# Six of eight memory heads computed densely instead of five, with the gathered heads weighted on ScalarE and added up on GpSimd

## The chip, the core and the metric

The kernel runs on one core of a Trainium2 chip. The core has five engines that work side by side and meet only through semaphores: TensorE (PE in the rows; PEld is its weight load), VectorE (DVE), ScalarE (ACT), GpSimd (POOL) and SyncE (SP), which issues DMAs. The metric is the device time of one launch in microseconds (us), the median of three runs.

## The reference, cut to what matters

The program is a small audio tower over 128 clips of 256 steps and 64 channels: a strided convolution with a norm, a small attention, a memory layer, another attention and a mixture of experts. The change is in the memory layer alone. For each token and each of 8 heads it takes 16 rows of a table of 4096 keys and values and sums them with softmax weights:

```python
scores, idx = jax.lax.top_k(sim, 16)                      # two sides, 64 subkeys each
index = idx[0][..., :, None] + 64 * idx[1][..., None, :]  # 256 candidates
score = scores[0][..., :, None] + scores[1][..., None, :]
final_scores, pk_idx = jax.lax.top_k(score, 16)
final_scores = softmax(final_scores)
ind = take_along_axis(index, pk_idx) + 4096 * head
k = einsum('bnhk,bnhkd->bnhd', final_scores, keys_table[ind])
v = einsum('bnhk,bnhkd->bnhd', final_scores, values_table[ind])
attn = softmax(where(causal, einsum('bihd,bjhd->bhij', q, k), -max))
out = einsum('bhij,bjhd->bhid', attn, v) @ Wo
```

## The kernel before, in words

Work goes in 64 pairs of clips (`PAIRS`), 2 x 128 tokens each. A token's sum over 16 rows is made in one of two ways.

**Gathered heads** (`GATHERED = 3`, so 6 head sums per pair). VectorE selects the 16 positions, GpSimd issues 16 indirect DMAs per head sum (`gather`, line 654), each of which brings one row of 128 numbers to each of 128 tokens, into one of `RING = 3` buffers `gath`. VectorE then weights and adds the 16 rows (`weigh`, lines 930 to 950): 4 products, 12 multiply-adds, and two adds at the end, the last into `kv`.

**Dense heads** (`DENSE = 5`). Here nothing is gathered. The whole table of the head, 4096 rows, is read as 32 chunks of 128 rows, and each chunk is multiplied with a weight for every row and token, nearly all of them zero. One chunk is one **beat**, so a pair has `BEATS` = 5 x 32 = 160 beats. Two beats go together:
- `ranks` (line 1414): two matmuls into a bank `p_s`, from `mov`;
- `penalty` (ACT, line 1169): a pass over the bank's 512 columns;
- `exponents` (line 1423): two more matmuls into the same bank;
- `exponent` (ACT, line 1174): exp of the bank into the weights `ew`;
- `product` (line 1436): table chunk by weights in float32, added up in `p_d`. One such product stands as two PE rows in the profile, so two beats have four.

There are three banks `p_s`, so TensorE can be at most three pairs of beats ahead of ScalarE, and the product of a chunk comes `LAG = 9` beats after its ranks. Ahead of each dense head TensorE and ScalarE prepare `mov` (`prepare`: VectorE lines 915 and 922, TensorE lines 1378, 1388 and 1397, ScalarE lines 1158 and 1160), and behind it the sum is emptied (line 1180), transposed (1443) and kept (1188).

**All else** of a pair (the convolution and first norm in `front`, `select`, the attentions and experts in `back`, the `tail`) is written as steps of little work. What sets their order is a table of due beats: each step yields the beat at which it is due (`FRONT`, `BACK`, `at_select`, `at_prep`, `at_weigh`), and `interleave` merges the steps of several pairs in the order of those beats into each engine's program. The order is fixed when the program is built; at run time each engine follows its own list and waits on semaphores. `spread` lays the steps of `BACK` evenly from beat 16 to beat `BEATS - 5`, so more beats mean more dense work between two steps. GpSimd holds each gather back until TensorE has done a given number of products.

Of the kernel before, what the change touches and what calls it, by code (L numbers as in the profile page):

```python
# [13 lines left out]
ALU = mybir.AluOpType  # L14
# [10 lines left out]
TOPK = 16  # L25
# [11 lines left out]
DENSE = 5  # L37
# [21 lines left out]
RING = 3  # L59
# [84 lines left out]
GATHER_STEP = BEATS / (2 * GATHERED * TOPK)  # L144
GATHER_AT = -TOPK * GATHER_STEP
LANES = 4
# [7 lines left out]
def at_weigh(m):  # L154

    return at_gather(m + 1, 0) + 6


def at_gather(m, k):

    return GATHER_AT + GATHER_STEP * (TOPK * m + k)

# [79 lines left out]
def build(nc, x, rows, conv_m, attn_w_src, wqpk_t, keys_t, wq, table, wo, wqkv, wout, wr, w1, b1_t, w2, dense_t, out):  # L242
# [206 lines left out]
    gathered = [[sem(f"gathered{p}_{m}") for m in range(2 * GATHERED)] for p in range(2)]  # L449
    summed = sem("summed")  # L450
# [117 lines left out]
    def _(pool):  # L568
# [89 lines left out]

        interleave(gather(Pair(0, 0, 0)))
        with pool.Fori(0, PAIRS // 2 - 1) as it:  # L660
            for q in range(2):
                interleave(gather(Pair(2 * it + q + 1, it + q, 1 - q)))
        interleave(gather(Pair(PAIRS - 1, (PAIRS - 1) // 2, 1)))

    @block.vector
    def _(dve):
# [263 lines left out]
        def weigh(pair):  # L930
            for m in range(2 * GATHERED):
                p, h = divmod(m, GATHERED)
                rows = gath[:, (2 * GATHERED * pair.par + m) % RING, :, :]
                share = kv_w[pair.par][:, HEADS * p + h, :]
                yield at_weigh(m)
                dve.wait_ge(gathered[pair.par][m], 16 * TOPK * pair.half + 16 * TOPK)
                for k in range(LANES):
                    V.tensor_scalar(rows[:, k, :], rows[:, k, :], share[:, k:k + 1], None, ALU.mult)  # L938
                V_sync()
                for first in range(LANES, TOPK, LANES):  # L940
                    yield at_weigh(m) + first / LANES
                    for k in range(LANES):
                        V.scalar_tensor_tensor(rows[:, k, :], rows[:, first + k, :], share[:, first + k:first + k + 1],  # L943
                                               rows[:, k, :], ALU.mult, ALU.add)
                    V_sync()
                yield at_weigh(m) + TOPK / LANES
                V.tensor_tensor(rows[:, 0:2, :], rows[:, 0:2, :], rows[:, 2:4, :], ALU.add)
                V_sync()
# [144 lines left out]
    def _(act):  # L1093
# [88 lines left out]
        def keep_dense(pair, d):  # L1182
            if d == 0:
                act.wait_ge(kv_w_ready, pair.n + 1)
# [466 lines left out]
```

## Time and profile before

| what | value |
|---|---|
| median of 3 runs | 11336.68 us (11332.49 to 11344.7) |
| profiled execution, its own time | 11344.7 us |
| its span, first to last instruction | 11343.0 us |
| TensorE busy | 10198.0 us, 90% |
| VectorE busy | 8728.9 us, 77% |
| ScalarE busy | 7603.9 us, 67% |
| GpSimd busy | 6186.2 us, 55% |
| mean granted TensorE clock | 0.980 |

Busy time is the time in which an engine has at least one instruction under way. Instructions of one engine overlap: a matmul shown as 0.38 us can be followed by the next 0.22 us after its start. Where an engine works without a pause, the distance between starts is therefore what an instruction costs, and the duration shown is longer.

### The profile page before, as it was taken

To read this page: it belongs to the slowest core of one execution; us is meant where nothing else is said; L and a number is where in the kernel's file an instruction comes from. 1 tells how busy PE (TensorE), PEld (TensorE's weight loads), DVE (VectorE), ACT (ScalarE), POOL (GpSimd) and SP (SyncE) were. 2 spreads that over 40 slices of the span, in tenths; PEclk is the share of its full clock that TensorE was granted. 3 is DMA by queue.
4 is the path that set the end of the run, shared out by engine and by line. 5 is a ranking of instruction groups with operands and counts; after the bars stand their busy time and mean duration, and the time that the engine had idled before them with its cause. 6 is when DMAs were issued, how large, how long until landed. Compare 5 with 4: busy or idle time off the path is not lost.

```text
span 11343.0 us, 281179 instructions
## 1 busy us (share of the span) xinstructions
PE 10198.0 (90%) x72608; PEld 8003.0 (71%) x72608; DVE 8728.9 (77%) x41793; ACT 7603.9 (67%) x17491; POOL 6186.2 (55%) x6186
## 2 busy tenths in 40 slices
PE   5998989989999899999998999999999989989998
PEld 4777767777777677777777777777777777777776
DVE  7877778778777787787777877777778778777783
ACT  4666666666666666666666666666666666666665
POOL 5555555555555555555555555555555555555553
PEclk9999999999999999999999999999999999999998
DMA  2333333333333333333333333333333333333332
GB/s 77 100 99 98 100 97 100 100 97 101 99 99 101 97 101 98 99 100 98 99 99 99 100 98 99 99 99 98 99 100 99 99 99 99 99 99 98 99 99 69
DMA packets 603820, 1108.58 MB, mean 98 GB/s; under 512 B 158672, under 2 KB 175568, under 8 KB 602192
## 3 DMA queue, kind: packets, MB, share of 16 engines
q1 hardware_dynamic: 405328, 686.35, 19.0%
q0 software_dynamic: 196608, 403.05, 14.2%
q8 instruction: 714, 11.70, 0.4%
q14 instruction: 882, 7.23, 0.2%
q10 hardware_dynamic: 288, 0.27, 0.0%
HBM read 1084.90 MB, written 4.19 MB: 96 GB/s over the span
## 4 chain that ended last, share of the span: by engine, by line
PE 54%; DVE 19%; ACT 15%; issue 7%; DVEq 4%; ACTq 1%; POOL 0%; DMA 0%; POOLq 0%
PE p_d L1436 20%; PE p_s L1414 6%; PE p_g L1378 5%; PE p_s L1423 5%; ACT ew L1174 4%; ACT p_s L1169 3%; DVE gath L943 3%; PE p_f L1362 2%; ACT prob L1242 2%; PE p_x L1585 2%; PE p_x L1521 2%; PE p_x L1578 2%; DVE rank_hot L915 1%; PE p_x L1507 1%; PE p_x L1514 1%
## 5 line engine op out<-in xcount | busy, mean ns | idle before, releaser
L654 POOL DMA_INDIRECT gath<-in_table,idx x6144 | 6161.9, 1003 | 5033.8 <-PE p_d L1436 3894.5
L1436 PE MATMUL p_d<-ew,tab 128*128 128x256 f32 x20480 | 5715.2, 390 | 11.5 <-ACT dense_t_sb L1180 4.2
L1169 ACT ACTIVATE p_s<-p_s 128x512 f32<-128x512 f32 x5120 | 3053.4, 596 | 2677.1 <-PE p_s L1414 2638.4
L1436 PEld LDWEIGHTS p_d<-ew,tab 128*128 128x128 f32 x20480 | 3411.4, 193 | 377.3 <-issue 46.5
L1174 ACT ACTIVATE ew<-p_s 128x512 f32<-128x512 f32 x5120 | 3077.0, 601 | 151.1 <-PE p_s L1423 149.6
L1423 PE MATMUL p_s<-mov,piece_sel 128*128 128x256 f16 x10240 | 1966.1, 274 | 284.8 <-ACT p_s L1169 275.0
L1414 PE MATMUL p_s<-mov,rank_sel 128*128 128x256 f16 x10240 | 1972.7, 275 | 47.2 <-issue 38.2
L1414 PEld LDWEIGHTS p_s<-mov,rank_sel 128*128 128x128 f16 x10240 | 966.1, 100 | 830.7 <-issue 279.4
L943 DVE SCALAR_TENSOR_TENSOR gath<-gath,kv_w 128x128 f32<-128x128 f32 x4608 | 1310.4, 346 | 64.2
L1423 PEld LDWEIGHTS p_s<-mov,piece_sel 128*128 128x128 f16 x10240 | 956.8, 98 | 533.2 <-issue 397.9
L915 DVE TENSOR_TENSOR rank_hot<-iota_k,rank_key 128x2048 f16<-128x2048 f16 x640 | 777.2, 1223 | 84.7 <-issue 72.1
L1378 PEld LDWEIGHTS p_g<-ident_rank,rank_hot 128*128 128x128 f16 x10240 | 675.6, 103 | 174.2 <-issue 96.6
L1378 PE MATMUL p_g<-ident_rank,rank_hot 128*128 128x128 f16 x10240 | 731.2, 229 | 50.0 <-ACT kv L1188 45.6
L755 DVE MAX8 top<-sim 128x8 f32<-128x64 f32 x2048 | 291.6, 212 | 569.1 <-ACT sim L1144 568.0
L922 DVE TENSOR_TENSOR rank_hot<-rank_hot,rank_val 128x1024 f16<-128x1024 f16 x640 | 424.3, 688 | 29.4 <-issue 0.9
L763 DVE FIND_INDEX8 top_i<-top,sim 128x8 uint32<-128x64 f32 x2048 | 410.1, 219 | 0.0
L785 DVE FIND_INDEX8 top_i<-top,sim 128x8 uint32<-128x64 f32 x2048 | 407.4, 219 | 2.3 <-issue 0.3
L938 DVE TENSOR_SCALAR gath<-gath,kv_w 128x128 f32<-128x128 f32 x1536 | 340.1, 291 | 83.3 <-DMA gath<-in_table,idx 68.3
L771 DVE MATCH_REPLACE8 sim<-top,sim 128x64 f32<-128x64 f32 x2048 | 403.0, 208 | 0.0
L1242 ACT ACTIVATE prob<-p_x,neg_max 128x128 f32<-128x128 f32 x1024 | 385.6, 409 | 13.5 <-DVE neg_max L962 13.5
L1160 ACT CAST mov<-p_g 128x512 f16<-128x512 f32 x640 | 391.4, 611 | 1.4 <-PE p_g L1388 0.8
L1362 PE MATMUL p_f<-score_w,xh_t 64*128 64x512 f32 x512 | 290.1, 647 | 32.4 <-ACT xh_t L1140 30.0
(238 smaller groups left out, 12024.7 us busy)
## 6 DMA issues: line engine op xcount, KB each, us to landing
tab<-in_dense_t SPq DMA_DIRECT2D x2560, 256.0 KB
gath<-in_table,idx POOLq DMA_INDIRECT x6144
xin<-in_x SPq DMA_DIRECT2D x64, 128.0 KB, 2.2
out<-h_out SPq DMA_DIRECT2D x64, 64.0 KB
row_consts<-in_rows SPq DMA_DIRECT2D x1, 548.0 KB, 4.5
w_sb<-in_w SPq DMA_DIRECT2D x1, 512.0 KB, 6.2
w_sb<-in_w ACTq DMA_DIRECT2D x1, 256.0 KB, 4.8
gath<-in_wqpk_t SPq DMA_DIRECT2D x1, 256.0 KB, 5.7
```

Of the source, the lines that this page charges most:

```text
L654: G.indirect_dma_start(out=gath[:, slot, k, :], out_offset=None, in_=table[:, :], in_offset=bass.IndirectOffsetOnAxis(ap=idx[pair.par][:, ...
L915: V.tensor_tensor(hots[p].rearrange("t r s c i -> t (r s) c i"), iota_k[:, :].rearrange("t (c i) -> t c i", i=2)[:, None, :, :].to_broadca ...
L922: V.tensor_tensor(hots[p][:, :, 0, :, :], hots[p][:, :, 0, :, :], rank_val[:, DENSE * p + d, :, None, :].to_broadcast([T, TOPK, SUBKEYS // ...
L943: V.scalar_tensor_tensor(rows[:, k, :], rows[:, first + k, :], share[:, first + k:first + k + 1], rows[:, k, :], ALU.mult, ALU.add)
L1169: A.activation(bank[:, :], bank[:, :], ACT.Relu, scale=-STEEP).then_inc(penalty_ready, 1)
L1174: A.activation(ew[:, slot:slot + 2, :].rearrange("m c t -> m (c t)"), p_s[u % PS_RING][:, :], ACT.Exp, scale=-1.0).then_inc(weights_ready, 1)
L1242: last = A.activation(prob[:, a, hp, :], px[:, a, T * hp:T * hp + T], ACT.Exp, bias=neg_max[:, h:h + 1], accum_out=row_sum[:, a, hp:hp + 1])
L1362: M(p_f[:, :], xh2_t[pair.par][lanes(p), :], score_w[lanes(p), 512 * s:512 * s + 512], start=True, stop=True).then_inc(sim_mm, 1)
L1378: last = M(p_g[:, T * p:T * p + T], rank_hot[p][:, r, :, :].rearrange("t s i -> t (s i)"), ident_rank[:, r, :], start=(r == 0), stop=(r == ...
L1414: last = M(p_s[u % PS_RING][:, 2 * T * i:2 * T * i + 2 * T], rank_sel[:, k + i, :], mov[mov_slot(d)][:, 0, :], start=(i == 0), stop=False, ...
L1423: last = M(p_s[u % PS_RING][:, 2 * T * i:2 * T * i + 2 * T], piece_sel[:, k + i, :], mov[mov_slot(d)][:, MAP_OF[layout], :], start=False, ...
L1436: M(p_d[:, 0:2 * T], tab[:, u % TAB_RING, i, :], ew[:, c % EW_RING, :], start=(k == 0), stop=(k == CHUNKS - 1)).then_inc(product_done, 1)
```

## The change

Six heads are dense and two are gathered. A pair then has 192 beats and 4 gathered head sums, with 64 indirect DMAs for 96. The weighting of gathered rows leaves VectorE: ScalarE makes 16 scaled copies per head sum, two at a time, and GpSimd adds the rows up, 8 + 4 + 2 + 1 rows at a time, near the end of the pair. `gath` has 4 buffers instead of 3, one per head sum of a pair. The due beats of gathers and weighting are laid out anew, and a wait for the weights moves from `keep_dense` to the first weighting. The core of the diff:

```diff
-DENSE = 5
+DENSE = 6
-RING = 3
+RING = 4
-GATHER_STEP = BEATS / (2 * GATHERED * TOPK)
-GATHER_AT = -TOPK * GATHER_STEP
-LANES = 4
+SUMS_AT = SELECT_END + 0.5
+GATHER_AT = SUMS_AT + 7 - BEATS
+GATHER_STEP = (BEATS - 28) / (2 * GATHERED * TOPK)
-def at_weigh(m):
-    return at_gather(m + 1, 0) + 6
+def at_weigh(m, part):
+    return at_gather(m + 1, 0) + 5 + 0.72 * TOPK * GATHER_STEP * part / 4
+def at_add(m):
+    return SUMS_AT + 7.5 * m
...
     @block.gpsimd
+        def add_up(pair, m):
+            p, h = divmod(m, GATHERED)
+            slot = (2 * GATHERED * pair.par + m) % RING
+            head = 2 * GATHERED * pair.n + m
+            hold(pool, scaled, head + 1)
+            for i, half in enumerate((8, 4, 2)):
+                if i > 0:
+                    hold(pool, halved, 3 * head + i)
+                G.tensor_tensor(gath[:, slot, 0:half, :], gath[:, slot, 0:half, :], gath[:, slot, half:2 * half, :],
+                                ALU.add).then_inc(halved, 1)
+            hold(pool, halved, 3 * head + 3)
+            G.tensor_tensor(kv[pair.par][:, p, :, h, :], gath[:, slot, 0, :].rearrange("t (s c) -> t s c", s=2),
+                            gath[:, slot, 1, :].rearrange("t (s c) -> t s c", s=2), ALU.add).then_inc(summed, 1)
+        def sums(pair):
+            for m in range(2 * GATHERED):
+                yield at_add(m) - BEATS
+                beat = BEATS * pair.n + int(at_add(m)) - LAG
+                hold(pool, product_done, beat)
+                add_up(pair, m)
...
     @block.vector
-        def weigh(pair):
-            for m in range(2 * GATHERED):
...
-                dve.wait_ge(gathered[pair.par][m], 16 * TOPK * pair.half + 16 * TOPK)
-                for k in range(LANES):
-                    V.tensor_scalar(rows[:, k, :], rows[:, k, :], share[:, k:k + 1], None, ALU.mult)
...
     @block.scalar
         def keep_dense(pair, d):
-            if d == 0:
-                act.wait_ge(kv_w_ready, pair.n + 1)
...
+        def weigh(pair):
+            for m in range(2 * GATHERED):
+                p, h = divmod(m, GATHERED)
+                slot = (2 * GATHERED * pair.par + m) % RING
+                for part in range(8):
+                    yield at_weigh(m, part / 2)
+                    if m == 0 and part == 0:
+                        act.wait_ge(kv_w_ready, pair.n + 1)
+                    if part == 0:
+                        act.wait_ge(gathered[pair.par][m], 16 * TOPK * pair.half + 16 * TOPK)
+                    for k in range(2 * part, 2 * part + 2):
+                        last = A.activation(gath[:, slot, k, :], gath[:, slot, k, :], ACT.Copy,
+                                            scale=kv_w[pair.par][:, HEADS * p + h, k:k + 1])
+                last.then_inc(scaled, 1)
...
     @block.tensor
-            last_user = u - PS_RING if u >= PS_RING else max(k for k in range(TWOS) if k % PS_RING == u) - TWOS
-            if positive(TWOS * pair.n + last_user + 1):
-                hold(pe, weights_ready, TWOS * pair.n + last_user + 1)
+            if positive(TWOS * pair.n + u - PS_RING + 1):
+                hold(pe, weights_ready, TWOS * pair.n + u - PS_RING + 1)
```

What it does to the lists of instructions is shown at three places.

ScalarE in the first softmax of `back`, before (L1169 and L1174 are penalty and exponent of a pair of beats, L1242 the softmax's exp):

```order
L1242 ACTIVATE prob,row_sum<-p_x,neg_max 128x128 x2
L1169 ACTIVATE p_s<-p_s 128x512
L1174 ACTIVATE ew<-p_s 128x512
L1169 ACTIVATE p_s<-p_s 128x512
L1174 ACTIVATE ew<-p_s 128x512
L1242 ACTIVATE prob,row_sum<-p_x,neg_max 128x128 x2
L1169 ACTIVATE p_s<-p_s 128x512
L1174 ACTIVATE ew<-p_s 128x512
L1242 ACTIVATE prob,row_sum<-p_x,neg_max 128x128 x2
L1169 ACTIVATE p_s<-p_s 128x512
L1174 ACTIVATE ew<-p_s 128x512
L1242 ACTIVATE prob,row_sum<-p_x,neg_max 128x128 x2
```

and the same stretch in the change, where L1179, L1184 and L1262 are those lines and L1232 is the weighting:

```order
L1262 ACTIVATE prob,row_sum<-p_x,neg_max 128x128 x2
L1179 ACTIVATE p_s<-p_s 128x512
L1184 ACTIVATE ew<-p_s 128x512
L1232 ACTIVATE gath<-gath,kv_w 128x128 x2
L1262 ACTIVATE prob,row_sum<-p_x,neg_max 128x128 x2
L1179 ACTIVATE p_s<-p_s 128x512
L1184 ACTIVATE ew<-p_s 128x512
L1262 ACTIVATE prob,row_sum<-p_x,neg_max 128x128 x2
L1232 ACTIVATE gath<-gath,kv_w 128x128 x2
L1179 ACTIVATE p_s<-p_s 128x512
L1184 ACTIVATE ew<-p_s 128x512
L1262 ACTIVATE prob,row_sum<-p_x,neg_max 128x128 x2
```

Penalty and exponent stand as before; between them parts of two scaled copies have come in.

VectorE in the selection of the next pair, before (L938, L943, L947 and L949 are the weighting, L970 a step of the attention, L915 the preparation of a dense head):

```order
L767 TENSOR_SCALAR pieces<-below 128x10x32
L938 TENSOR_SCALAR gath<-gath,kv_w 128x128 x4
L771 MATCH_REPLACE sim<-top,sim 128x64 x4
L943 SCALAR_TENSOR_TENSOR gath<-gath,kv_w 128x128 x8
L771 MATCH_REPLACE sim<-top,sim 128x64 x4
L943 SCALAR_TENSOR_TENSOR gath<-gath,kv_w 128x128 x4
L970 TENSOR_TENSOR k_t<-p_x,row_inv 128x512
L913 REGISTER_ALU
L915 TENSOR_TENSOR rank_hot<-iota_k,rank_key 128x2048
L774 SCALAR_TENSOR_TENSOR pieces<-below,pieces 128x10x32
L947 TENSOR_TENSOR gath<-gath 128x256
L949 TENSOR_TENSOR kv<-gath 128x2x64
```

and in the change (L799, L803, L806 are L767, L771, L774):

```order
L980 TENSOR_TENSOR k_t<-p_x,row_inv 128x512
L790 TENSOR_TENSOR below<-sim,top 128x384
L795 MAX_INDEX top_i<-top,sim 128x8 x8
L799 TENSOR_SCALAR pieces<-below 128x12x32
L971 REGISTER_ALU
L972 TENSOR_REDUCE neg_max<-p_x 128x8
L803 MATCH_REPLACE sim<-top,sim 128x64 x8
L806 SCALAR_TENSOR_TENSOR pieces<-below,pieces 128x12x32
L812 MAX top<-sim 128x8 x8
```

The weighting is gone from between the steps; `pieces` is 12 x 32 wide instead of 10 x 32.

GpSimd at the end of a pair in the change (L675 and L678 add up one head sum, L661 is a gather of the next pair):

```order
L675 TENSOR_TENSOR gath<-gath 128x1024
L520 ISA
L675 TENSOR_TENSOR gath<-gath 128x512
L520 REGISTER_ALU
L675 TENSOR_TENSOR gath<-gath 128x256
L520 REGISTER_ALU
L678 TENSOR_TENSOR kv<-gath 128x2x64
L520 ISA x3
L661 DMA gath<-in_table,idx 128x128
```

The first gather of the next pair stands behind the first head sum's additions; in the program before, GpSimd had gathers only.

## Rows read from the trace of the kernel before

**Rows 1.** The page, part 1: busy us, share of the span, instructions of each engine.
```profile
PE 10198.0 (90%) x72608; PEld 8003.0 (71%) x72608; DVE 8728.9 (77%) x41793; ACT 7603.9 (67%) x17491; POOL 6186.2 (55%) x6186
```

**Rows 2.** Windows, matmuls of line 1414 alone, between two boundaries: length, PE and weight-load busy.
```profile
140.40:11096.80 10956.40, 1941.64 (x10080) 950.54 (x10080) 0.98 0.34 99
```

**Rows 3.** Windows: length, PE, weight-load, DVE, ACT, POOL busy, clock, DMA share, GB/s.
```profile
140.40:11096.80 10956.40, 9964.03 (x71165) 7816.95 (x71165) 8564.86 (x41037) 7453.61 (x17119) 6061.28 (x6045) 0.98 0.34 99
5014.42:5019.72 5.30, 5.30 (x33) 4.15 (x32) 5.07 (x36) 5.30 (x20) 3.97 (x5) 1.00 0.46 131
5111.44:5117.42 5.98, 5.81 (x41) 4.42 (x40) 5.37 (x19) 5.70 (x14) 4.10 (x5) 1.00 0.43 132
```

**Rows 4.** Timeline of PE, two dense beats: start, us, operation, count.
```profile
5682.42 0.38 PE L1414 MATMUL p_s<-mov,rank_sel 128*128 128x256 f16 x2
...
5682.85 1.03 PE L1436 MATMUL p_d<-ew,tab 128*128 128x256 f32 x4
5683.72 0.38 PE L1414 MATMUL p_s<-mov,rank_sel 128*128 128x256 f16 x2
```

**Rows 5.** Timeline of ACT in a softmax stretch: start, us, operation.
```profile
5013.53 0.58 ACT L1169 ACTIVATE p_s<-p_s 128x512 f32<-128x512 f32 x1 [0.22 <-PE p_s L1414]
5014.02 0.59 ACT L1174 ACTIVATE ew<-p_s 128x512 f32<-128x512 f32 x1
5014.50 0.37 ACT L1242 ACTIVATE prob<-p_x,neg_max 128x128 f32<-128x128 f32 x1
5014.75 0.21 ACT L1242 ACTIVATION_READ_ACCUMULATOR prob<-p_x,neg_max 128x1 f32 x1
5014.84 0.38 ACT L1242 ACTIVATE prob<-p_x,neg_max 128x128 f32<-128x128 f32 x1
```

**Rows 6.** Timeline of PE where a head is prepared: start, us, operation, count.
```profile
5032.49 1.06 PE L1378 MATMUL p_g<-ident_rank,rank_hot 128*128 128x128 f16 x16
5033.39 0.38 PE L1414 MATMUL p_s<-mov,rank_sel 128*128 128x256 f16 x2
...
5110.73 0.39 PE L1388 MATMUL p_g<-ident_h,pieces 128*128 128x128 f16 x4
5110.95 0.65 PE L1436 MATMUL p_d<-ew,tab 128*128 128x256 f32 x2
...
5112.64 0.41 PE L1397 MATMUL p_g<-ident_h,pieces 128*64 128x128 f16 x8 [0.17 <-ACT mov L1160]
5112.98 0.70 PE L1436 MATMUL p_d<-ew,tab 128*128 128x256 f32 x2
```

**Rows 7.** Groups of DVE: count, busy us, mean ns, idle before.
```profile
L943 DVE SCALAR_TENSOR_TENSOR gath<-gath,kv_w 128x128 f32<-128x128 f32 x4608 | 1310.4, 346 | 64.2
L915 DVE TENSOR_TENSOR rank_hot<-iota_k,rank_key 128x2048 f16<-128x2048 f16 x640 | 777.2, 1223 | 84.7 <-issue 72.1
...
L938 DVE TENSOR_SCALAR gath<-gath,kv_w 128x128 f32<-128x128 f32 x1536 | 340.1, 291 | 83.3 <-DMA gath<-in_table,idx 68.3
...
L1076 DVE TENSOR_TENSOR k_t<-k_t,w_full 128x1024 f32<-128x1024 f32 x64 | 78.4, 1225 | 5.9
```

**Rows 8.** Groups of ACT: the scaled copy of 128 elements.
```profile
L1188 ACT ACTIVATE kv<-p_g,fin_r 128x128 f32<-128x128 f32 x640 | 201.5, 376 | 0.7 <-PE p_g L1443 0.7
```

**Rows 9.** Groups of POOL: the gathers, and its longest pass over 1024 elements.
```profile
L654 POOL DMA_INDIRECT gath<-in_table,idx x6144 | 6161.9, 1003 | 5033.8 <-PE p_d L1436 3894.5 <-issue 1050.6 <-DVE idx L871 88.6
...
L617 POOL TENSOR_SCALAR_AFFINE_SELECT rank_sel<-rank_sel 64x1024 f16<-64x1024 f16 x4 | 4.9, 1258 | 0.1
```

**Rows 10.** Waits of PE: who waited for whom, us in total, times, longest.
```profile
PE p_s L1423 <- ACT p_s L1169: 275.0, 315, 2.4
PE p_x L1559 <- DVE prob_t L1001: 129.3, 63, 2.3
PE p_g L1443 <- ACT mov L1158: 126.5, 192, 1.0
PE p_x L1554 <- DVE l_a L996: 105.4, 63, 1.7
```

More of the change, by code:

```diff
@@ L449, in build @@
     gathered = [[sem(f"gathered{p}_{m}") for m in range(2 * GATHERED)] for p in range(2)]
+    scaled = sem("scaled")
+    halved = sem("halved")
     summed = sem("summed")
@@ L661, in _ @@
             for q in range(2):
-                interleave(gather(Pair(2 * it + q + 1, it + q, 1 - q)))
-        interleave(gather(Pair(PAIRS - 1, (PAIRS - 1) // 2, 1)))
+                own = Pair(2 * it + q + 1, it + q, 1 - q)
+                interleave(sums(Pair(2 * it + q, it, q)), gather(own))
+        last = Pair(PAIRS - 1, (PAIRS - 1) // 2, 1)
+        interleave(sums(Pair(PAIRS - 2, (PAIRS - 2) // 2, 0)), gather(last))
+        interleave(sums(last))
     @block.vector
@@ L928, in prep @@
                 yield from prepare(pair, d)
-        def weigh(pair):
-            for m in range(2 * GATHERED):
[L932 to L935, printed above, removed]
-                dve.wait_ge(gathered[pair.par][m], 16 * TOPK * pair.half + 16 * TOPK)
-                for k in range(LANES):
-                    V.tensor_scalar(rows[:, k, :], rows[:, k, :], share[:, k:k + 1], None, ALU.mult)
[L939 to L948, printed above, removed]
-                V.tensor_tensor(kv[pair.par][:, p, :, h, :], rows[:, 0, :].rearrange("t (s c) -> t s c", s=2),
-                                rows[:, 1, :].rearrange("t (s c) -> t s c", s=2), ALU.add).then_inc(summed, 1)
         def nothing(pair):
@@ L1089, in _ @@
         V_sync()
-        over_pairs(dve, front, select, prep, nothing, back, weigh, nothing, nothing)
+        over_pairs(dve, front, select, prep, nothing, back, nothing, nothing, nothing)
     @block.scalar
@@ L1211, in tail @@
             keep_dense(pair, DENSE - 1)
-        def nothing(pair):
-            return iter(())
+        def weigh(pair):
[12 more added lines that the diff above has]
+                last.then_inc(scaled, 1)
         def sums(pair):
@@ L1294, in back @@
             A.preload_act_table_set("natural_log_exp_and_others")
-        over_pairs(act, front, select, prep, tail, back, nothing, sums, dense)
+        over_pairs(act, front, select, prep, tail, back, weigh, sums, dense)
     @block.tensor
```

## The prediction

> **What bounds the kernel now.** I read the busy shares first. TensorE is busy 90% of the span, VectorE 77%, ScalarE 67%, GpSimd 55% [rows 1]. The reader is to see that TensorE is nearly full and that the others have room, so the first question is what the change adds to TensorE.
>
> Next comes the length of a pair, from the windows. From the first rank matmul of the first pair to that of the last there are 10956.4 us with 10080 rank matmuls of line 1414 [rows 2], 160 for each of 63 pairs, so a pair lasts 173.9 us. In that stretch TensorE is busy 9964.0 us, 158.2 us per pair, and idle 15.8 us; VectorE is busy 135.9, ScalarE 118.3 and GpSimd 96.2 us per pair [rows 3].
>
> Then the timeline of TensorE where only dense work stands. Two ranks start at 5682.42, the products at 5682.85, the next ranks at 5683.72 [rows 4]. Two beats cost 1.30 us and leave no gap: TensorE is at its limit there, and ScalarE, which needs 0.49 us for a penalty and 0.48 us for an exponent by the distance of starts [rows 5], 0.97 us in all, is not. 80 pairs of beats make 104.0 us of the 173.9. The other 69.9 us are preparation, `front`, `select`, `back` and all waits. A stretch of 8 beats takes 5.30 us while ScalarE is busy for all of it, and another with two small preparation steps 5.98 us [rows 3]; the floor is 4 x 1.30 = 5.20 us.
>
> The list of waits shows that TensorE's idle time has many owners: 275.0 us on ScalarE's penalty, 126.5 us on ScalarE's copy of `mov`, 129.3 and 105.4 us on two steps of VectorE [rows 10], which is 4.3, 2.0, 2.0 and 1.6 us per pair.
>
> **The change part by part**, per pair of clips.
>
> *One more dense head on TensorE.* 16 pairs of beats at 1.30 us are 20.8 us [rows 4]. Its preparation: 32 matmuls of line 1378, where 16 take 5033.39 - 5032.49 = 0.90 us, so 1.8 us; line 1388 takes 5110.95 - 5110.73 = 0.22 us, line 1397 5112.98 - 5112.64 = 0.34 us [rows 6]; the two transposes of line 1443 I put at 0.2 us, an estimate from the 0.22 us of line 1388. The sum is 23.4 us. Nothing hides it, because no beat is skipped and the engine has no pause in such a stretch. Nothing is taken from TensorE by the change, since gathered heads cost it nothing.
>
> *Looseness of the added beats.* The window of 5.98 us has 8 beats (5.20) and the two small steps (0.56), so 0.2 us are lost in 8 beats, 0.9 us in 32. From the waits, the mean loss per head is 275.0 / 320 = 0.9 us on the penalty and 126.5 / 320 = 0.4 us on `mov` [rows 10]. These overlap. I take 1.5 us, with bounds 0 and 3.
>
> *Weighting on ScalarE.* 64 copies of 128 x 128 with a scale per token. The trace has the same shape from PSUM, line 1188, mean 376 ns [rows 8]; the softmax's exp of that shape has 0.25 us from its start to the next [rows 5]. The price is 16.0 to 24.1 us; I take the lower end, since copies stand in twos and starts count. The new head adds 16 x 0.97 = 15.5 us and about 2 us of copies, an estimate of three fills, one emptying and two kept halves at 0.25 to 0.49 us each. ScalarE goes from 118 to about 152 us per pair of some 200, so on the average it stays below TensorE. It matters where it stands close: in the softmax stretch of the order, 4 exps in twos become, with the beats between, 5 x 0.97 + 8 x 0.34 = 7.6 us for 10 beats in which dense work alone takes TensorE 6.5 us. Three parts of weighting add 3 x 0.50 = 1.5 us there. Elsewhere a pair of beats leaves 0.33 us on ScalarE, a part of 0.50 us comes every 3.7 beats (0.27 us per two beats), so it just fits until a fill comes too. I take 2.5 us of new waits for TensorE. The lower end is 0, all of it covered; the upper end is the whole of what ScalarE gets, 33.5 us instead of 23.4.
>
> *VectorE.* It loses lines 938 and 943, (340.1 + 1310.4) / 64 = 25.8 us [rows 7], and their two closing adds; it gains two passes of 1.22 us of line 915 [rows 7] and two at most as long, under 4.9 us. VectorE is not what sets the pace, so these 21 us are not gained. Only its steps that TensorE waits for can gain: 2.0 + 1.6 us per pair [rows 10], and the steps of `back` also get more beats between them. I take 1.5 us off; the ends are 0 and 5.
>
> *GpSimd.* 32 gathers fewer at 1.003 us are 32 us less [rows 9]. The adding up is 1920 elements per partition and head sum in four instructions. VectorE's pass over 1024 elements takes 1225 ns [rows 7], 2.3 us for 1920; GpSimd's one-input pass over 1024 takes 1258 ns [rows 9], and with two inputs at twice that 4.7 us. I take 5 us, 20 us per pair, and GpSimd has 84 us of work in 200. The Trainium skill (GPSIMD Engine Reference, side-by-side cycle accounting) has about 2.6 cycles per element for this addition, from which an estimate of 4.2 us per head sum follows; no row here shows it, and the sum would be the same. What is queued behind the additions are the gathers of the next pair's first head sum. They and the four sums have from beat 164.5 to beat 25.5 of the next pair, 53 beats or some 55 us, for 16 gathers of 1.0 us and 4 sums: the sums come too late only above (55 - 16) / 4 = 9.7 us each. Price here 0.
>
> *Ring, moved wait, due beats.* Four buffers for four head sums: a gather waits for a sum one pair back, which is never late. The weights' wait now stands at beat 25.5, long after they are made. 0.
>
> The sum is 23.4 + 1.5 + 2.5 - 1.5 = 25.9 us per pair, 26 rounded. I apply it 64 times, since the last pair's own beats count as well: 11343 + 64 x 26 = 13007 us of span, 13009 with the 1.7 us around it. The profiled execution was 8 us above the median, so the forecast is 13000 us.
>
> **The rivals.**
>
> *The added ScalarE work shows in full.* For it: TensorE's longest wait is on the penalty, and in one window ScalarE is busy from end to end. Against: ScalarE has 33% of the span free. Each pair is 33.5 us longer: 11343 + 64 x 33.5 = 13487, about 13480 us. Near it lies the plain ratio, each beat as long as now: 173.9 x 192 / 160 = 208.7 us, 34.8 more, 13570 us.
>
> *The waits recede.* VectorE is lighter by 21 us and the steps of `back` lie 20% more beats apart, so nearly half of the 15.8 us of idle time goes. The pair is 23.4 - 7 = 16.4 us longer, 12390 us. Against: the two waits on VectorE are 3.6 us together, and ScalarE's get no shorter.
>
> *TensorE has room for the head: no slower than before.* Busy time of matmuls overstates the load, since they overlap. The weight loads are busy 7816.95 / 63 = 124.1 us per pair [rows 3], 71%; a head adds a fifth of that or less, 149 us, still under 173.9. If the beats then fit between the waits, the time stays at 11340 us, and it needs two beats to run in under 1.30 us or 23.4 us of waits to go; it decides where TensorE's own pace in dense beats is not the limit. The Trainium skill (Perfetto Trace Analysis, Identifying the Most-Contended Engine) says this as a rule: matmul busy share is a bad measure of the room left, weight-load busy share is a good one. The trace speaks against it here: with weight loads busy 4.15 of 5.30 us, no more than 78%, eight beats still take 5.30 us, and all 15.8 us of idle time together are less than the 23.4 added.
>
> **How the numbers follow.** The forecast case has 0.62, the ScalarE case with the plain ratio 0.20, receding waits 0.14, no slower 0.04. The range: below it lie the last rival and some of the third, above it a tail of the second. With the unknown terms at their ends (looseness 0 to 3, ScalarE 0 to 10, VectorE 0 to -5, and a part of the third rival) a pair is 18.5 to 35 us longer: 12520 to 13580 us. A change of 0.2% is about what a measurement of this kernel can tell. Faster by more than that has 0.03, within it 0.01, slower 0.96.
>
> **What would show it.** Right: 192 beats in about 200 us; ranks again 1.30 us apart in dense stretches; TensorE at 90% or a little more, ScalarE near 76%, VectorE near 55%, GpSimd near 42%; waits of line 1423's successor on the penalty above 4.3 us per pair. The ScalarE case would show that wait at 10 us or more per pair. Receding waits would show TensorE idle for 10 us or less. Wrong altogether: dense pairs of beats below 1.30 us, or long waits of ScalarE on gathered rows or of TensorE on the sums.

## The result, and the profile after

| what | before | after |
|---|---|---|
| median | 11337.76 us (4 runs) | 12567.35 us (12565.14 to 12571.1, 4 runs) |
| ratio, 95% interval | | 1.1084 (1.1066 to 1.1104) |
| span of the profiled execution | 11343.0 us | 12563.4 us |

The change made the kernel 11% slower, 1230 us or 19.2 us per pair. The direction was forecast; the size was 26 us per pair (13000 us). The measured time lies just inside the lower end of the stated range (12520 us), between the forecast and the rival of the receding waits (12390 us), and nearer to the rival.

The page of the changed kernel, busy us and share of the span by engine, answers to [rows 1]:

```profile
span 12563.4 us, 306871 instructions
...
PE 11693.5 (93%) x83744; PEld 9217.1 (73%) x83744; DVE 7596.5 (60%) x34881; ACT 9887.8 (79%) x24019; POOL 5630.3 (45%) x5162
```

TensorE is fuller than before (93% against 90%), VectorE lighter (60% against 77%), ScalarE heavier (79% against 67%). The windows between the first rank matmul of the first pair and that of the last, first with the rank matmuls alone, then all of them, answer to [rows 2, 3]; columns are length, then busy us by engine, clock, DMA:

```profile
137.70:12288.35 12150.65, 2327.67 (x12096) 1169.71 (x12097) 0.99 0.32 90
```

```profile
137.70:12288.35 12150.65, 11435.44 (x82127) 9013.54 (x82127) 7454.06 (x34233) 9701.78 (x23545) 5511.84 (x5031) 0.99 0.32 90
```

63 pairs in 12150.65 us are 192.9 us per pair against 173.9, 19.0 more. TensorE is idle 11.4 us of a pair against 15.8. Its waits, who waited for whom, us in total, times, longest, answer to [rows 10]:

```profile
PE p_g L1398 <- ACT kv L1196: 208.2, 63, 3.5
PE p_s L1442 <- ACT p_s L1179: 169.7, 324, 2.1
PE p_g L1462 <- ACT mov L1168: 139.4, 256, 0.5
...
PE p_x L1578 <- DVE prob_t L1011: 1.4, 1, 1.4
```

The reader is to see what is missing. The waits of lines 1559 and 1554 on VectorE, 129.3 and 105.4 us in [rows 10], are gone (line 1559 is line 1578 here): 1.4 us are left of the first and the second is not in the list. The wait on the penalty fell from 275.0 to 169.7 us, though ScalarE has more to do. One wait grew: the first matmuls of the preparation (line 1398, line 1378 before) wait 208.2 us for ScalarE's `kv` copy, 3.3 us per pair. Before it was 45.6 us.

The added dense work runs as before. Two beats of the changed kernel, start, us, operation, answer to [rows 4]:

```profile
6010.76 0.38 PE L1433 MATMUL p_s<-mov,rank_sel 128*128 128x256 f16 x2
6010.98 0.38 PE L1442 MATMUL p_s<-mov,piece_sel 128*128 128x256 f16 x2
6011.20 1.03 PE L1455 MATMUL p_d<-ew,tab 128*128 128x256 f32 x4
6012.06 0.38 PE L1433 MATMUL p_s<-mov,rank_sel 128*128 128x256 f16 x2
```

From ranks to ranks it is 6012.06 - 6010.76 = 1.30 us, to the hundredth what it was.

### The profile page after: what moved, and what is told of

Same layout as the page of the kernel before. It is cut to its first block, busy times and chain, and to the rows that moved or that the text cites. A ratio compares the mean times of both kernels' runs of the same rounds, so it can differ in the third digit from the quotient of the medians.

```text
span 12563.4 us, 306871 instructions
## 1 busy us (share of the span) xinstructions
PE 11693.5 (93%) x83744; PEld 9217.1 (73%) x83744; DVE 7596.5 (60%) x34881; ACT 9887.8 (79%) x24019; POOL 5630.3 (45%) x5162
## 4 chain that ended last, share of the span: by engine, by line
PE 73%; ACT 20%; issue 5%; DVE 1%; ACTq 1%; POOL 0%; DVEq 0%; POOLq 0%
PE p_d L1455 32%; PE p_s L1433 9%; PE p_s L1442 8%; PE p_g L1398 6%; ACT ew L1184 6%; ACT p_s L1179 5%; ACT gath L1232 3%; PE p_f L1382 2%; PE p_x L1604 2%; PE p_x L1540 2%; ACT prob L1262 2%; PE p_x L1597 2%; PE p_x L1526 1%; PE p_g L1462 1%; PE p_x L1578 1%
## 5 line engine op out<-in xcount | busy, mean ns | idle before, releaser
L1455 PE MATMUL p_d<-ew,tab 128*128 128x256 f32 x24576 | 6841.3, 388 | 53.2 <-ACT dense_t_sb L1190 48.9
L661 POOL DMA_INDIRECT gath<-in_table,idx x4096 | 4240.5, 1035 | 5567.4 <-PE p_d L1455 4431.8
L1179 ACT ACTIVATE p_s<-p_s 128x512 f32<-128x512 f32 x6144 | 3683.0, 599 | 2019.2 <-PE p_s L1433 2005.0
L1455 PEld LDWEIGHTS p_d<-ew,tab 128*128 128x128 f32 x24576 | 4049.6, 191 | 600.2 <-issue 239.4
L1184 ACT ACTIVATE ew<-p_s 128x512 f32<-128x512 f32 x6144 | 3709.1, 604 | 69.7 <-PE p_s L1442 69.7
L1442 PE MATMUL p_s<-mov,piece_sel 128*128 128x256 f16 x12288 | 2360.7, 274 | 209.4 <-ACT p_s L1179 169.7
L1433 PE MATMUL p_s<-mov,rank_sel 128*128 128x256 f16 x12288 | 2364.3, 274 | 38.9 <-issue 38.9
L675 POOL TENSOR_TENSOR gath<-gath 128x1024 f32<-128x1024 f32 (+2 forms) x768 | 1212.1, 1578 | 1227.4 <-PE p_d L1455 1132.2
L1232 ACT ACTIVATE gath<-gath,kv_w 128x128 f32<-128x128 f32 x4096 | 1451.9, 418 | 0.0
L947 DVE TENSOR_TENSOR rank_hot<-iota_k,rank_key 128x2048 f16<-128x2048 f16 x768 | 1130.5, 1486 | 86.1 <-issue 62.8
L1398 PE MATMUL p_g<-ident_rank,rank_hot 128*128 128x128 f16 x12288 | 887.1, 230 | 208.8 <-ACT kv L1196 208.2
L803 DVE MATCH_REPLACE8 sim<-top,sim 128x64 f32<-128x64 f32 x2048 | 402.3, 209 | 0.0
```

The source lines that it names most:

```text
L661: G.indirect_dma_start(out=gath[:, slot, k, :], out_offset=None, in_=table[:, :], in_offset=bass.IndirectOffsetOnAxis(ap=idx[pair.par][:, ...
L675: G.tensor_tensor(gath[:, slot, 0:half, :], gath[:, slot, 0:half, :], gath[:, slot, half:2 * half, :], ALU.add).then_inc(halved, 1)
L947: V.tensor_tensor(hots[p].rearrange("t r s c i -> t (r s) c i"), iota_k[:, :].rearrange("t (c i) -> t c i", i=2)[:, None, :, :].to_broadca ...
L1179: A.activation(bank[:, :], bank[:, :], ACT.Relu, scale=-STEEP).then_inc(penalty_ready, 1)
L1184: A.activation(ew[:, slot:slot + 2, :].rearrange("m c t -> m (c t)"), p_s[u % PS_RING][:, :], ACT.Exp, scale=-1.0).then_inc(weights_ready, 1)
L1232: last = A.activation(gath[:, slot, k, :], gath[:, slot, k, :], ACT.Copy, scale=kv_w[pair.par][:, HEADS * p + h, k:k + 1])
```

## The experiments

All ratios are against the kernel before, run beside it on the same chip. "Per pair" is a difference of medians divided by 64.

### 1. The sixth dense head alone

`weigh` stays on VectorE as in the kernel before.

```diff
-DENSE = 5
+DENSE = 6
-RING = 3
+RING = 4
```

> The sixth dense head alone: the kernel before with DENSE = 6 and RING = 4, the four gathered head sums still weighted and added on VectorE. TensorE gets the same 23.4 us per pair as in the change. Theory A (the lighter VectorE is what took TensorE's waits away, 4.3 us per pair on VectorE's steps): here VectorE keeps two thirds of its weighting, so a good part of these waits stays and the time is 12750 to 12850 us. Theory B (the waits went because 192 beats leave more dense work between two steps): the waits go here too, and with ScalarE lighter than in the change the time is 12450 to 12570 us.

Measured: 12360.75 us, ratio 1.0896 (1.0878 to 1.0914). The head costs 15.9 us per pair here, less than its 23.4 us on TensorE, and below the window of either theory. So moving the weighting to ScalarE and GpSimd, with the new due beats, made things worse by 206.6 us, 3.2 us per pair, and something gave 7 us back when the head came in. At this point theory B (the steps stand farther apart) looked right.

### 2. The new path alone

Five dense heads, weighting on ScalarE, adding up on GpSimd. Because six head sums would not fit four buffers if all were added at the end of the pair, each sum is added up after the gathers of the next:

```diff
-DENSE = 6
+DENSE = 5
...
+                yield at_gather(m + 1, 0) - 0.3
+                hold(pool, product_done, BEATS * pair.n + int(at_gather(m + 1, 0) - 1) - LAG)
+                add_up(before if m == 0 else pair, (m - 1) % (2 * GATHERED))
```

> The new path alone: five dense heads and 160 beats as before, but the six gathered head sums are weighted on ScalarE (96 scaled copies per pair) and added up on GpSimd, each soon after its weighting, RING = 4. Theory A: TensorE's waits on VectorE go, 4.3 us per pair, and ScalarE's copies cost 0 to 2.5 us: 11060 to 11220 us, faster than before. Theory B: the steps stand as close as before, so the waits stay and ScalarE's 24 us more per pair (118 to 142 of 174) make new ones: 11340 to 11700 us.

Measured: 11799.93 us, ratio 1.0402 (1.0385 to 1.042), 7.1 us per pair slower. TensorE's waits there:

```profile
PE p_s L1439 <- ACT p_s L1175: 463.6, 548, 5.9
PE p_g L1413 <- ACT mov L1166: 225.2, 171, 4.4
```

VectorE's two waits are gone here as well, with 160 beats. That did not fit theory B. TensorE's waits on ScalarE took more than their place: 463.6 us on the penalty with 96 copies per pair. The size is beyond both theories. A further reason may be seen in ScalarE's own list: it waits for rows that have not landed, 6.2 us per pair, where in the change it never does:

```profile
ACT gath L1228 <- DMA gath<-in_table,idx: 393.9, 147, 6.3
```

Here GpSimd's additions stand between the gathers. Whether they make the rows late was not tried.

### 3. The change without ScalarE's weighting

One of the 16 copies of each head sum stays.

```diff
-                    for k in range(2 * part, 2 * part + 2):
+                    for k in range(15, 16 if part == 7 else 15):
```

> The change with 15 of the 16 scaled copies of each head sum left out on ScalarE, so the gathered rows are added up unweighted but for one. If ScalarE's weighting makes TensorE wait as forecast (2.5 us per pair): 12567 - 160 = 12410 us. If it stands beside TensorE's work: 12550 us or more. If it shows in full (16 us per pair): 11550 us.

Measured: 12306.69 us, ratio 1.0848 (1.083 to 1.0866). 60 copies fewer per pair give 260.7 us, 4.1 us per pair, where 2.5 had been forecast. The wait on the penalty is 68.0 us in place of 169.7, 1.6 us per pair; the rest lies in smaller waits and in pauses too short for the list.

### 4. The change without GpSimd's additions of 8, 4 and 2 rows

```diff
-            for i, half in enumerate((8, 4, 2)):
-                if i > 0:
-                    hold(pool, halved, 3 * head + i)
-                G.tensor_tensor(gath[:, slot, 0:half, :], gath[:, slot, 0:half, :], gath[:, slot, half:2 * half, :],
-                                ALU.add).then_inc(halved, 1)
-            hold(pool, halved, 3 * head + 3)
```

> The change with the additions of 8, 4 and 2 rows left out on GpSimd; only the last one into kv stands. Their 20 us per pair were put at no cost. If they hold VectorE up (a step of 2 elements of line 703 has a mean of 1214 ns there against 160 ns before) and TensorE waits for that near the end of the pair, 2 us per pair or more come back: 12440 us or less. If not: 12550 to 12580 us.

Measured: 12571.35 us, ratio 1.1082 (1.1063 to 1.11), 4 us from the change. GpSimd's additions cost nothing, as forecast. VectorE is at 55% of the time here, against 60% in the change.

### 5. The steps of BACK squeezed, six dense heads

```diff
-BACK = spread(TAIL_END + 1, BEATS - 5,
+BACK = spread(TAIL_END + 1, 160 - 5,
```

> Six dense heads with the weighting on VectorE (the kernel of the first experiment, 12361 us, 189.7 us per pair), but the steps of BACK are laid over beats 16 to 155 as with five heads, so the added 32 beats stand behind them in one block. Spread theory: the head's own 22 to 23.4 us show, and TensorE's idle time per pair goes from 9.6 us back towards the 15.8 of the kernel before: 12650 to 12850 us. Rival (the added beats themselves, or the looser place of select and the experts, took the waits away, wherever BACK's steps stand): 12340 to 12450 us.

Measured: 12322.61 us, ratio 1.0861 (1.0843 to 1.0879), 38 us less than the kernel of experiment 1, and below the rival's window too. The spread theory falls: with the steps as close as in the kernel before, the waits stay away (1.4 us on `prob_t`, 0.9 us on `l_a`).

### 6. Four dense heads

One small buffer of the selection (`chosen`) also gets memory of its own, since it no longer fits where it lay, and the last two beats of a pair take another bank `p_s`, since 64 is not a multiple of 3.

```diff
-DENSE = 5
+DENSE = 4
-RING = 3
+RING = 4
...
+if TWOS % PS_RING == 1:
+    PS_BANK[-1] = 1
```

> The other direction: four dense heads, 128 beats, four gathered (8 head sums per pair) weighted on VectorE, RING = 4; the last pair of beats of a pair takes another bank, since 64 is not a multiple of 3. If each dense head is worth what the sixth cost (15.9 us per pair), TensorE's side is 173.9 - 15.9 = 158 us per pair, and waits grow as steps stand closer. GpSimd's 128 gathers at some 1.25 us from start to start need 160 us, VectorE's work is about 146 us. TensorE theory: 158 to 160 us per pair, 10350 to 10500 us, faster than both kernels. GpSimd theory: gathers become the pace, 165 us per pair or more, 10800 us or more; where gathers also wait for VectorE, it could be 11300 us.

Measured: 12044.18 us, ratio 1.0621 (1.0604 to 1.0639), worse than all I had expected. The page, and below it TensorE's waits:

```profile
PE 9253.4 (77%) x61472; PEld 7134.7 (59%) x61472; DVE 9295.7 (77%) x44097; ACT 6468.6 (54%) x15059; POOL 8381.5 (70%) x8234
```

```profile
PE p_s L1436 <- ACT p_s L1182: 550.6, 86, 9.0
PE p_f L1353 <- DVE xh L702: 432.3, 64, 34.4
PE p_x L1552 <- DVE xh L702: 318.0, 63, 5.6
PE p_x L1567 <- DVE l_a L1009: 300.0, 64, 5.0
```

No engine is full, TensorE is idle 42 us per pair, and three of its four longest waits name VectorE, which has two more head sums to weight. The mean granted clock is 0.893. This turned the question to VectorE: a dense head more takes two gathered head sums off it, in the change and in experiment 1 alike.

### 7. Five dense heads without VectorE's weighting

The first product and the last addition stay; the rest of each head sum is left out, and nothing is put on ScalarE or GpSimd.

```diff
-                for k in range(LANES):
+                for k in range(1):
                     V.tensor_scalar(rows[:, k, :], rows[:, k, :], share[:, k:k + 1], None, ALU.mult)
                 V_sync()
-                for first in range(LANES, TOPK, LANES):
-                    yield at_weigh(m) + first / LANES
-                    for k in range(LANES):
-                        V.scalar_tensor_tensor(rows[:, k, :], rows[:, first + k, :], share[:, first + k:first + k + 1],
-                                               rows[:, k, :], ALU.mult, ALU.add)
-                    V_sync()
                 yield at_weigh(m) + TOPK / LANES
-                V.tensor_tensor(rows[:, 0:2, :], rows[:, 0:2, :], rows[:, 2:4, :], ALU.add)
-                V_sync()
```

> The kernel before, five dense heads, with VectorE's weighting left out but for one product and the last addition of each head sum (the sums are not formed), and nothing put on ScalarE or GpSimd. VectorE theory (its weighting is what makes TensorE wait with five heads): TensorE's idle time falls from 15.8 towards 9 us per pair, as with six heads, and the time is 10850 to 11070 us. Rival (the added beats took the waits away, whatever VectorE does): 11280 to 11340 us.

Measured: 10675.93 us, ratio 0.9412 (0.9396 to 0.9428). VectorE's weighting costs the kernel before 10.4 us per pair, twice what I had put as the most. By the two pages TensorE is idle 7.2 us per pair less, and busy 3.3 us less (9988.0 us against 10198.0) with the same 72608 matmuls. The loss lies in two stretches. The same 16 and 8 beats of a pair, first in the kernel before, then here (length, busy us of PE, weight loads, DVE, ACT, POOL, clock, DMA):

```profile
5086.77:5111.44 24.67, 19.20 (x140) 15.59 (x139) 19.94 (x52) 11.25 (x26) 12.94 (x11) 0.86 0.25 70
5117.42:5126.24 8.82, 5.76 (x35) 4.28 (x34) 7.65 (x44) 5.14 (x12) 5.97 (x7) 1.00 0.44 128
```

```profile
4792.37:4808.70 16.33, 15.51 (x139) 12.97 (x138) 14.67 (x26) 10.00 (x24) 13.28 (x11) 1.00 0.34 108
4814.69:4820.12 5.43, 5.43 (x35) 4.44 (x34) 4.56 (x33) 4.88 (x12) 3.97 (x5) 1.00 0.53 159
```

These 24 beats take 33.5 us in the one and 21.8 in the other. This pair is 12.2 us longer in all, somewhat more than the mean of 10.4, so the rest of it is the same within a few tenths. How a pause comes about is seen in the second window. The timeline of VectorE, ScalarE and TensorE in the kernel before (start, us, operation, what ended the idle time):

```profile
5112.33 0.29 DVE L1017 TENSOR_TENSOR h<-h,xh 128x128 f32<-128x128 f32 x1
5112.70 1.14 DVE L943 SCALAR_TENSOR_TENSOR gath<-gath,kv_w 128x128 f32<-128x128 f32 x4
5113.91 0.81 DVE L865 TENSOR_TENSOR sim<-sim 128x1248 f16<-128x1248 f16 x1
5114.80 2.39 DVE L943 SCALAR_TENSOR_TENSOR gath<-gath,kv_w 128x128 f32<-128x128 f32 x8
5117.26 1.45 DVE L869 TENSOR_REDUCE idx_f<-sim 128x48 f32<-128x1248 f16 x1
5118.79 0.21 DVE L871 TENSOR_TENSOR idx<-idx_f,table_base 128x48 int32<-128x48 f32 x1
5118.91 0.34 DVE L1021 BATCH_NORM_STATS2 b_stats<-h 128x6 f32<-128x64 f32 x2
```

```profile
5120.07 0.20 ACT L1277 ACTIVATE b_log<-b_var 128x2 f32<-128x2 f32 x1 [2.32 <-DVE b_var L1027]
5120.34 0.20 ACT L1279 ACTIVATE b_rstd<-b_log 128x2 f32<-128x2 f32 x1
5120.45 0.58 ACT L1169 ACTIVATE p_s<-p_s 128x512 f32<-128x512 f32 x1
```

```profile
5121.17 0.38 PE L1423 MATMUL p_s<-mov,piece_sel 128*128 128x256 f16 x2 [2.06 <-ACT p_s L1169]
```

`h` is ready at 5112.6. Its statistics (line 1021) start at 5118.91, because 12 multiply-adds of the weighting and three steps of the selection (lines 865, 869 and 871) stand in between. ScalarE waits 2.32 us for `b_var`, its penalty stands behind that wait, and TensorE waits 2.06 us for the penalty. The list of TensorE's waits puts this down to ScalarE's penalty. The other half of the story is in ScalarE's own list for the kernel before, and that row is gone in this experiment:

```profile
ACT b_log L1277 <- DVE b_var L1027: 148.5, 63, 2.6
```

### 8. Six dense heads with a heavier weighting on VectorE

```diff
-                    for k in range(LANES):
+                    for k in (0, 1, 2, 3, None, 0, 1, 2, 3):
+                        if k is None:
+                            V_sync()
+                            continue
                         V.scalar_tensor_tensor(rows[:, k, :], rows[:, first + k, :], share[:, first + k:first + k + 1],
```

> Six dense heads with VectorE's weighting (12361 us), where each multiply-add of the weighting is made twice, so VectorE has 16.6 us per pair more and its share of the time is again near the 77% of the kernel before. Its values are other than the reference's. VectorE theory: TensorE's waits on VectorE come back, 3 to 6 us per pair: 12550 to 12750 us. Rival (with 192 beats there is room for VectorE's steps at any load): 12350 to 12420 us.

Measured: 12725.07 us, ratio 1.1217 (1.1198 to 1.1235). 364 us come back, 5.7 us per pair, by VectorE's work alone and with all 192 beats in place. VectorE is at 71% of the time, not at 77%. The first row of TensorE's waits is now `xh`:

```profile
PE p_f L1343 <- DVE xh L689: 297.0, 64, 24.7
```

In experiment 1 this wait is 68.3 us, so 3.6 of the 5.7 us are here. It is not one of the waits that the kernel before had: `prob_t` is at 1.4 us, `l_a` at 0.7 us and the penalty at 77.1 us. The run shows that VectorE's work can hold TensorE up at 192 beats too. It does not bring back the waits that went.

### 9. One product per head sum on VectorE, five dense heads

GpSimd adds up after the gathers of the next head sum, as in experiment 2, and `RING` is 4. The product:

```diff
+                V.tensor_tensor(gath[:, slot, :, :], gath[:, slot, :, :],
+                                kv_w[pair.par][:, HEADS * p + h, :, None].to_broadcast([T, TOPK, KV]), ALU.mult
+                                ).then_inc(scaled, 1)
```

> A candidate to beat both: five dense heads, each gathered head sum weighted by one VectorE instruction of 2048 elements (2.3 us by the 1225 ns of 1024 elements, against 5.0 us in 18 instructions before) and added up on GpSimd, ScalarE as before. VectorE theory: 30 - 14 = 16 us per pair less on VectorE take about half of the 6 us of waits away: 11050 to 11250 us. Rival (GpSimd's 40 us per pair of additions hold VectorE and the gathers up, or one long VectorE instruction delays its steps as much as many short ones): 11340 to 11600 us.

Measured: 11310.38 us, ratio 0.9967 (0.9956 to 0.9979): faster than before, by 0.3%, and in neither window. The instruction takes 2314 ns, as expected. But VectorE is at 75% of the time, only 2 points lower, since GpSimd's additions now lengthen its other steps (line 915's work takes 1421 ns against 1223), and two steps of VectorE still have 149.2 (`xn`) and 110.5 us (`prob_t`) of TensorE's waits.

### 10 and 11. The same work in other places

The kernel before with nothing left out and nothing moved between engines. The numbers are the due beats of the six head sums, which stood at 6, 32.7, 59.3, 86, 112.7 and 139.3:

```diff
-RING = 3
+RING = 4
+WEIGH_AT = (6, 32.7, 59.3, 136, 140.5, 145)
 def at_weigh(m):
-    return at_gather(m + 1, 0) + 6
+    return WEIGH_AT[m]
```

> The kernel before with its weighting whole and on VectorE, but the head sums 3, 4 and 5 of a pair due at beats 136, 140.5 and 145 instead of 86, 112.7 and 139.3, where VectorE has 18 of 25 us free in the kernel without weighting, and RING = 4 so that the gathers need not wait for them. Place theory (the 10.4 us that VectorE's weighting costs per pair arise in three stretches, beats 96 to 112 and 120 to 128, where TensorE or ScalarE waits for a step of VectorE that stands behind weighting): most of it comes back, 10700 to 10900 us. Load theory (VectorE's 77% makes waits wherever its work stands): 11200 to 11340 us.

The second kernel has other beats. Two of the later sums also lie one beat earlier than in the first:

```diff
+WEIGH_AT = (15, 45, 51, 135, 139.5, 145)
```

> As the last, with head sums 0, 1 and 2 also moved, to beats 15, 45 and 51 from 6, 32.7 and 59.3, where VectorE is least busy in the first half. Place theory: no more than 1 us per pair from the last kernel, since no stretch of the first half lost time to weighting: 10680 to 10900 us. Load theory: 11200 to 11340 us.

Measured: 10676.48 us, ratio 0.9408 (0.9392 to 0.9423), and 10942.57 us, ratio 0.9644 (0.9628 to 0.966). The first is the fastest kernel of the study: 5.9% faster than the kernel before and 15% faster than the change. It has the time of the kernel without weighting to 1 us, with VectorE at 82%, as the page shows, and the windows below it:

```profile
PE 9992.7 (94%) x72608; PEld 7910.4 (74%) x72608; DVE 8747.0 (82%) x41793; ACT 7595.1 (71%) x17491; POOL 6471.7 (61%) x6186
```

```profile
4793.99:4810.32 16.33, 15.51 (x140) 12.98 (x139) 14.54 (x25) 10.00 (x24) 13.40 (x10) 1.00 0.35 105
4816.30:4821.73 5.43, 5.43 (x35) 4.43 (x34) 4.47 (x31) 4.89 (x12) 4.21 (x5) 1.00 0.50 156
```

The load theory falls; the same 24 beats take 21.8 us. `RING = 4` was not run by itself. But in [rows 9] the gathers' idle time is all put down to TensorE, to issue and to `idx`, so none of it to a head sum that holds a buffer, and experiment 7 has the same time with three buffers. The second kernel, 4.2 us per pair above the first, went beyond the 1 us expected and above its window. Its only new wait names the step that one of its moved head sums stands ahead of, 2.6 us per pair, and TensorE's busy time is 1.5 us per pair longer (10086.1 us against 9992.7):

```profile
PE p_x L1531 <- DVE k_t L973: 165.4, 63, 3.8
```

## Why the prediction was right, and where it missed

The direction came from the first term, and the first term was right. The size missed in the terms that give time back. Set end to end, these runs make up the whole change:

| step | per pair | from medians | forecast |
|---|---|---|---|
| VectorE's weighting away, five heads | -10.4 us | 10675.93 - 11343.97 | -1.5 us |
| sixth dense head, no weighting anywhere | +25.5 us | 12306.69 - 10675.93 | 23.4 + 1.5 us |
| ScalarE's 60 of 64 copies | +4.1 us | 12567.35 - 12306.69 | +2.5 us |
| sum | +19.2 us | | +25.9 us |

The first and third rows differ in one thing. The second does not: its later kernel also has the change's due beats, four buffers, the one product left of each head sum on ScalarE, and GpSimd's additions, which experiment 4 shows to cost nothing. The worth of a part also hangs on the order in which it is taken. At six dense heads the four head sums that VectorE still weights in experiment 1 cost no more than 0.8 us per pair over experiment 3 (12360.75 - 12306.69). The 10.4 us belong to six head sums at the beats of the kernel before. Why four at six heads cost so little, because they are two fewer or because they fall on other beats, was not separated.

That the measured time lies in the range is in part luck. VectorE's 10.4 us lie outside the 0 to 5 that I had allowed. With the other terms as forecast the sum would have been 17.0 us per pair, below the range's 18.5; ScalarE's copies and the head came out 2.2 us dearer and brought it to 19.2. The ends of the range do not follow from the terms either: these add up to 18.4 and 36.4 us, not 35.

**The dense head on TensorE.** The sum is right, 25.5 us for 24.9, and so are the 1.30 us per two beats. The split is not: from experiment 7 to experiment 3 TensorE's busy time grows by 25.0 us per pair (9988.0 to 11587.9 us) and its idle time by 0.5 us, for 23.4 and 1.5 forecast. In experiment 1 the head shows as 15.9 us: 25.5, less the 10.4 of VectorE's weighting in the kernel before, plus the 0.8 us that the four sums left cost.

**VectorE.** This is the step that missed. I wrote that VectorE "is not what sets the pace, so these 21 us are not gained" and bounded the gain by the two rows that name VectorE as the releaser, 3.6 us, with 5 at the end. It was 10.4, measured at five dense heads. Two parts were missed. The wait on the penalty, 4.3 us per pair, I gave to ScalarE's load; without VectorE's weighting it is 73.9 us in all (1.2 per pair), so some three quarters of it was VectorE one step further back, as the timeline of experiment 7 shows. ScalarE's wait of 148.5 us on `b_var`, 63 times, stood in its own list of waits, and I had read TensorE's alone. In the changed kernel it is 2.6 us, once. The page of the kernel before has a row that follows such chains, and I had passed over it: the chain of work that ended last, followed back from the last instruction, as shares of the span by engine. Here it is, and below it that of experiment 10, where the same work stands elsewhere:

```profile
PE 54%; DVE 19%; ACT 15%; issue 7%; DVEq 4%; ACTq 1%; POOL 0%; DMA 0%; POOLq 0%
PE 70%; ACT 17%; issue 6%; DVE 4%; DVEq 1%; ACTq 1%; POOL 0%; DMA 0%; POOLq 0%
```

An engine with 19% of this chain was part of what set the pace. The share is not the price: 19% of a pair would be 33 us.

The other part is that a pause of TensorE can be paid for twice: in the window with 24.67 us the granted clock is 0.86, and in that without weighting 1.00.

That second part shows in single rows. After a pause of 2.30 us, 16 matmuls that take 0.90 us in [rows 6] take 1.70 us, from 5101.97 to 5103.67. The window of these 1.70 us, last below, has a granted clock of 0.50, the lower of the two levels:

```profile
5098.31 2.71 PE L1559 MATMUL p_x<-wout_sb,prob_t 64*128 64x64 f32 x32 [2.30 <-DVE prob_t L1001]
5100.95 1.22 PE L1436 MATMUL p_d<-ew,tab 128*128 128x256 f32 x2
5101.97 1.91 PE L1378 MATMUL p_g<-ident_rank,rank_hot 128*128 128x128 f16 x16
5103.67 1.17 PE L1436 MATMUL p_d<-ew,tab 128*128 128x256 f32 x2
```

```profile
5101.97:5103.67 1.70, 1.70 (x17) 1.70 (x16) 1.42 (x9) 0.37 (x1) 0.69 (x1) 0.50 0.24 59
```

The Trainium skill (TensorE: Matmul & The Clock Gate, What's actually happening) has the idle array at 1.2 GHz and the busy one at 2.4 GHz, and the trace agrees, with 1.70 against 0.90 us. The mean clock is 0.980 in the kernel before and 0.994 without the weighting, 1.4% of 174, so by estimate some 2.4 us of the 10.4; TensorE's busy time fell by 3.3.

**ScalarE.** Mis-sized, 4.1 us for 2.5, within its bounds. The working for the softmax stretch takes five pairs of beats and three parts of the weighting, where the list ahead of the prediction shows three and two. The forecast sign of it, a wait on the penalty above 4.3 us per pair, was wrong: it is 169.7 / 64 = 2.7 us, because VectorE's share of that wait left as ScalarE's came. The copies have a mean of 418 ns (1451.9 us for 4096) against 376 in [rows 8], and at 79% ScalarE is 3 points over the forecast. With 96 copies and 160 beats the same path costs more: experiment 2 is 1124 us, 17.6 us per pair, above the kernel without any weighting. ScalarE waits 6.2 us per pair there for rows that landed late. How the 17.6 us divide between that, the copies and the additions was not tried.

**GpSimd.** Right in its price of 0. The four instructions of a head sum take 2420, 1451, 864 and 600 ns, 5.3 us for the 5 forecast, and removing the first three leaves the time the same within 4 us. What was left out is their hold on VectorE: it is at 60% where 55% was forecast, and at 55% without them. The longest of the four:

```profile
L675 POOL TENSOR_TENSOR gath<-gath 128x1024 f32<-128x1024 f32 x256 | 619.4, 2420 | 1136.1 <-PE p_d L1455 1132.2
```

**Ring, moved wait, due beats.** Priced at 0, and no wait in the changed kernel names the ring or the weights. But the new end of a pair brought a wait of 3.3 us per pair of line 1398's matmuls on ScalarE's `kv` copy. It is 207.0 us in experiment 1 too, and 45.6 us with five heads, so it belongs to six heads and their order, not to the new path. It falls to 53.5 us where `BACK` is squeezed (experiment 5). In the forecast it was in no term; it is part of the 25.5 us. It is paid for twice as well. In the changed kernel:

```profile
5306.42 1.86 PE L1398 MATMUL p_g<-ident_rank,rank_hot 128*128 128x128 f16 x16 [3.33 <-ACT kv L1196]
5308.08 0.63 PE L1433 MATMUL p_s<-mov,rank_sel 128*128 128x256 f16 x2
```

16 matmuls take 1.66 us for 0.90, and the granted clock stays at 0.50 for 5.07 us, so in this pair some 2.5 us come on top of the 3.33, by estimate.

**The rivals.** "The waits recede" had 16.4 us per pair for 19.2, and its mechanism is borne out in part. Its sign, TensorE idle for 10 us or less, was missed by little (11.4). Steps lying farther apart did nothing (experiment 5). Without VectorE's weighting the waits are gone (experiment 7), but with all of it in other places they are gone too (experiment 10), so it is not VectorE's load as such. I had argued against this rival with the same 3.6 us. ScalarE's work does not show in full: it costs 4.1 us beyond TensorE's term, where the rival had some 10. "TensorE has room" fell with the 1.30 us.

What stays open: why VectorE's four head sums cost so little at six heads; whether the sixth head's own 25.5 us would be less with its end of pair in another order, and of what the 2.5 us are made that ScalarE's copies cost beyond their 1.6 us on the penalty.

## What to carry to other kernels

A wait list names the last link. Before a wait is booked on an engine, ask what that engine itself was waiting for just ahead of it; in a chain of in-order engines one with 23% of its time free can still hold the others up. In these runs the cost of work on such an engine was a matter of place: look for work with slack that stands ahead of a step another engine waits for, and move it to where the engine is idle, before it is moved to another engine or replaced. And when a change adds and removes at once, run each part alone: terms of 25.5, -10.4 and 0.8 us looked like one of 15.9.

## What the runs showed of the hardware

GpSimd's additions lengthen VectorE's instructions. In the changed kernel a VectorE step of two elements (line 703) and the comparison of line 947 have these means; with the additions left out they are 301 and 1242 ns, and in the kernel before 160 and 1223:

```profile
L703 DVE SCALAR_TENSOR_TENSOR f_tmp<-f_mv,f_rstd 128x2 f32<-128x2 f32 x128 | 155.4, 1214 | 819.4 <-ACT f_rstd L1122 805.1 <-issue 7.5
...
L947 DVE TENSOR_TENSOR rank_hot<-iota_k,rank_key 128x2048 f16<-128x2048 f16 x768 | 1130.5, 1486 | 86.1 <-issue 62.8
```

One such step, and the addition beside it: it starts 0.05 us into the addition and ends with it, at 5320.0.

```profile
5317.65 2.37 POOL L675 TENSOR_TENSOR gath<-gath 128x1024 f32<-128x1024 f32 x1
5317.70 2.34 DVE L703 SCALAR_TENSOR_TENSOR f_tmp<-f_mv,f_rstd 128x2 f32<-128x2 f32 x1 [13.53 <-ACT f_rstd L1122]
```

The Trainium skill (SBUF — State Buffer, SBUF: two separate sides) states that VectorE and GpSimd share one pair of ports, which a VectorE instruction takes in a two-port mode, or with two inputs in SBUF beside a GpSimd instruction that reads SBUF, and that whoever starts first holds it for a whole instruction while the other is blocked. The trace agrees: a step of two inputs that takes 0.16 us by itself took 2.34 us beside an addition of 2.37 us. It cost no time here: with the additions left out the kernel is 4 us from the change.

A step's duration being drawn out is one cost, a pause of TensorE another: with four dense heads, where TensorE pauses most, the mean granted clock fell to 0.893.
